# Small and whole products alternate in a step of causal linear attention: output between the two parts of the results, keys and heads turned between the fills

## The chip, the cores and the metric

One core of a Trainium2 chip. The metric is the device time of one execution in microseconds (us), median of the runs. A step of batch b is named by its chunk c = 0 to 7; batches are counted from 0 to 7.

## The reference

```python
xn = layernorm(x)                                   # x: 8 batches x 1024 tokens x 128
q, k, v = heads(xn @ Wq.T), heads(xn @ Wk.T), heads(xn @ Wv.T)   # 16 heads of 64
q, k = q / max_norm(q), k / max_norm(k)             # over the tokens of a batch
kv = cumsum(k[..., :, None] * v[..., None, :])      # causal: over the tokens
num = cumsum(v) + einsum(q, kv)
den = arange(1, n + 1) + einsum(q, cumsum(k))
attn = (num / den).reshape(b, n, 1024) @ Wo.T + bo
ffn = sum over the top 2 of 8 experts: (silu(xn @ gate) * (xn @ up)) @ down, weighted
out = x + attn + ffn
```

## The kernel before

All is float32, with the projections split into a high and a low part (three products each). The kernel has two main stages: attention with routing (up to about 976 us of the profiled span), and the experts' tiles with the final sum. The change touches the first stage alone.

A batch of 1024 tokens is 8 chunks of 128 tokens, and step g = 8b + c of the main loop does one chunk of attention for batch b, and beside it a share of the projections for batch b+1 (`more` is true but for the last batch). Each engine runs its own list, written out by hand, and they meet at semaphores. What PE (TensorE) does in a step, with the name used in the texts:

- the first part of the results, in `heads_from` up to its last `a_I` increment: the sums before each half chunk (`sel` x `VC`, L1273) and q times the state (L1281), 72 recorded products, nearly all 64x64. The second part (L1292): the masked scores times the values, 64 products. Both add up in the four banks "N".
- `transpose_x` (L1165, named xT) turns the normalised tokens, `values` (L1157 to L1159 with `Wvh`) makes v of chunk g+2, six products of 512 columns.
- `project` (L1327), named the output product: 16 whole products of the turned heads of chunk g-1 and Wo.
- `outer` (L1307): the state's increments of chunk g+1, 64 small products. `keys` (L1241): 16 turns of 64x64 for chunk g+2. `scores` (L1255): 64 small products for chunk g+2 (in step 0 also for g+1, in steps 6 and 7 partly none).
- `norms` (L1194): column norms of the squares; `fill` (L1157 to L1159 with `Wh`): q or k of the next batch for two chunks and four heads, six whole products; four fills a step, keys in even steps, queries in odd ones; `logits` in even steps.
- `turn` (L1317): 8 turns of the finished heads of chunk g.

What the others do. DVE (VectorE): `attended` (L880) adds the output product to x; `heads` (L847 to L856) divides num by den, 3 pieces twice; `x_lo` (L776, L779) in steps 0, 2, 4 and 5; `state` (L876); `mask` (L839); the statistics of a later batch (L752); `norm_max` (L795); `copy_fill` (L785), one for each fill; and the routing, of which `place_rows` (from L926) is in step 3 (step 1 in the last batch). ACT (ScalarE): `heads_out` (L591) copies the turned heads into numT, `x_hi` (L566), `values_out` (L585), `keys_out` (L580), `scale_q` (L598), `normalise`, and `square` (L574), one for each fill, which needs the fill that DVE has copied. POOL scatters the routed tokens; it waits for the second part's `a_N`.

What sets the order: each engine's list, and the eight PSUM banks. The banks go round: `psum_order` lists every job of PE that takes a bank, in the order of PE's list, and job n takes bank n mod 8. `wait_bank` makes it wait until job n-8 has been emptied, by the semaphore that `FREED` names. So a new order of the jobs also changes who waits for whom. `project(g-1)` waits for `numT`, two `heads_out` of chunk g-1 (`e_nT`). In ACT's list `heads_out(g-1)` is the first entry of step g:

```python
for g in range(C):
    ...
    if c > 0:
        heads_out(g - 1)
```

Step 7 of a batch has an order of its own (norms and fills first, project(g-1) and turn behind), which the change leaves alone, and so has step 0, where project(g-1) is the first job.

## Time and profile before

| | us |
|---|---|
| median of 3 runs | 1328.65 (1325.36 to 1331.25) |
| the profiled execution | 1329.19 |
| its span, first to last instruction | 1327.4 |
| mean granted TensorE clock | 0.974 |

Busy time is the time in which an engine has an instruction under way. In a timeline each row is a start, a duration, and the instruction; with "xN" it is N instructions put together, and the duration is their busy time or extent, in which neighbours overlap by a little. So a group's length is best read as the start of the next group minus its own. What stands in square brackets is the idle time ahead and what ended it; "issue" is a wait for nothing that the profile shows. A PE product of float32 that is no turn is recorded as two.

### The profile page before, as it was taken

To read this page: it belongs to the slowest core of one execution; us is meant where nothing else is said; L and a number is where in the kernel's file an instruction comes from. 1 tells how busy PE (TensorE), PEld (TensorE's weight loads), DVE (VectorE), ACT (ScalarE), POOL (GpSimd) and SP (SyncE) were. 2 spreads that over 40 slices of the span, in tenths; PEclk is the share of its full clock that TensorE was granted. 3 is DMA by queue.
4 is the path that set the end of the run, shared out by engine and by line. 5 is a ranking of instruction groups with operands and counts; after the bars stand their busy time and mean duration, and the time that the engine had idled before them with its cause. 6 is when DMAs were issued, how large, how long until landed. Compare 5 with 4: busy or idle time off the path is not lost.

```text
span 1327.4 us, 59258 instructions
## 1 busy us (share of the span) xinstructions
PE 1213.9 (91%) x23888; PEld 1072.6 (81%) x23889; DVE 940.6 (71%) x2662; ACT 708.8 (53%) x1683; POOL 366.6 (28%) x599
## 2 busy tenths in 40 slices
PE   6799999999999999999999999989969999999960
PEld 5588878878888887888788788878869999999950
DVE  6778778877877877787787768758755555556534
ACT  4466566656656664665666466545534444444420
POOL 5100111111211121111111111102745555555546
PEclk9899999999999999999999999999989999999985
DMA  5000000000000000000000000020122222222228
GB/s 214 2 4 6 11 12 12 15 11 12 15 12 11 12 16 10 12 14 13 12 11 12 15 12 14 12 95 16 43 78 63 62 60 64 60 64 60 62 70 346
DMA packets 36132, 54.59 MB, mean 41 GB/s; under 512 B 7504, under 2 KB 26608, under 8 KB 35664
## 3 DMA queue, kind: packets, MB, share of 16 engines
q1 hardware_dynamic: 25744, 29.02, 7.0%
q0 software_dynamic: 9024, 18.20, 4.1%
q8 instruction: 175, 2.87, 0.9%
q10 hardware_dynamic: 1152, 4.19, 0.8%
q14 instruction: 37, 0.30, 0.1%
HBM read 28.33 MB, written 23.06 MB: 39 GB/s over the span
## 4 chain that ended last, share of the span: by engine, by line
PE 80%; DVE 11%; issue 4%; DMA 1%; ACT 1%; POOL 1%; POOLq 0%; SPq 0%; DVEq 0%; ACTq 0%
PE bank L1157 10%; PE bank L1159 9%; PE bank L1158 9%; PE bank L1327 8%; PE bank L1434 7%; PE bank L1255 5%; PE bank L1307 5%; PE bank L1292 5%; PE bank L1281 4%; PE bank L1194 4%; PE bank L1427 3%; PE bank L1317 3%; PE bank L1241 3%; DVE qs L785 2%; PE bank L1273 2%
## 5 line engine op out<-in xcount | busy, mean ns | idle before, releaser
L478 POOL COPY xn<-meta 128x2 f32<-128x2 f32 x128 | 25.5, 199 | 727.6 <-PE bank L1292 726.6
L535 POOL DMA_INDIRECT expert_rows<-yt,wdi x136 | 132.5, 975 | 142.6 <-ACT yt L707 116.4
L1157 PE MATMUL bank<-xTh,Wh 128*128 128x256 f32 x512 | 153.5, 300 | 4.3 <-DVEq L812 2.5
L580 ACT ACTIVATE kn<-bank 128x512 f32<-128x512 f32 x128 | 69.5, 595 | 152.9 <-PE bank L1241 152.9
L598 ACT ACTIVATE qs<-qs,cvec 128x128 f32<-128x128 f32 x480 | 146.1, 395 | 0.6 <-DVE cvec L831 0.2
L1158 PE MATMUL bank<-xTh,Wl 128*128 128x256 f32 x512 | 146.3, 286 | 0.0
L1159 PE MATMUL bank<-xTl,Wh 128*128 128x256 f32 x512 | 146.3, 286 | 0.0
L1157 PEld LDWEIGHTS bank<-xTh,Wh 128*128 128x128 f32 x512 | 99.4, 194 | 52.5 <-issue 46.1
L1327 PEld LDWEIGHTS bank<-WoT,numT 128*128 128x128 f32 x1024 | 123.3, 194 | 16.0 <-issue 11.6
L482 POOL DMA_INDIRECT sorted_tokens<-xn,slot x128 | 125.4, 979 | 39.2 <-POOL xn L478 39.2
L1113 DVE TENSOR_TENSOR xtTl<-bank,xtTh 128x128 fp32r<-128x128 f32 x137 | 40.0, 292 | 129.4 <-ACT xtTh L702 118.9
L1327 PE MATMUL bank<-WoT,numT 128*128 128x128 f32 x1024 | 128.8, 280 | 0.8 <-ACT numT L591 0.8
L1434 PE MATMUL bank<-dn,aT 128*128 x828 | 119.5, 281 | 0.0
L585 ACT ACTIVATE vaug<-bank 128x512 f32<-128x512 f32 x128 | 75.3, 596 | 79.1 <-PE bank L1159 74.3
L707 ACT ACTIVATE yt<-bank,wd 128x128 f32<-128x128 f32 x138 | 50.7, 367 | 122.8 <-PE bank L1434 122.8
L839 DVE SCALAR_TENSOR_TENSOR A<-bank,causal 128x512 f32<-128x512 f32 x128 | 82.0, 686 | 48.1 <-PE bank L1255 48.1
L1157 PE MATMUL bank<-guh,xtTh 128*128 x272 | 111.8, 411 | 3.2 <-DVE xtTl L1113 1.6
L856 DVE TENSOR_TENSOR num<-bank,rden 64x256 f32<-64x256 f32 x256 | 108.2, 423 | 8.0
L1434 PEld LDWEIGHTS bank<-dn,aT 128*128 128x128 f32 x828 | 105.2, 192 | 6.8 <-issue 0.4
L574 ACT ACTIVATE sq<-ks 128x512 f32<-128x512 f32 x128 | 77.2, 630 | 62.0 <-DVE ks L785 55.2
L574 ACT ACTIVATE sq<-qs 128x512 f32<-128x512 f32 x128 | 77.5, 630 | 54.9 <-DVE qs L785 45.4
L1158 PEld LDWEIGHTS bank<-xTh,Wl 128*128 128x128 f32 x512 | 99.7, 195 | 0.0
(211 smaller groups left out, 2995.9 us busy)
## 6 DMA issues: line engine op xcount, KB each, us to landing
xt<-sorted_tokens SPq DMA_DIRECT2D x137, 66.0 KB
er<-expert_rows SPq DMA_DIRECT2D x16, 512.0 KB, 6.5
xa<-in_x SPq DMA_DIRECT2D x8, 512.0 KB, 11.4
out<-ot ACTq DMA_DIRECT2D x8, 512.0 KB, 6.2
gu<-in_gate_up_w SPq DMA_DIRECT2D x1, 2816.0 KB, 10.4
expert_rows<-yt,wdi POOLq DMA_INDIRECT x136
sorted_tokens<-xn,slot POOLq DMA_INDIRECT x128, 2.3
wraw<-in_wkq SPq DMA_DIRECT2D x2, 512.0 KB, 5.8
```

What stands on the lines that cost most here:

```text
L482: pool.indirect_dma_start(xs_d, bass.IndirectOffsetOnAxis(ap=slot[:, g % XR, k:k + 1], axis=0), xn[:, g % XR, :], None).then_inc(c_out[k][ ...
L535: pool.indirect_dma_start(ys_d, bass.IndirectOffsetOnAxis(ap=wdi[:, r:r + 1], axis=0), yt[:, r, :], None).then_inc(f_sc[r], 16)
L574: act.activation(sq[:, f % 4], src[:, G % NCP, 2 * (f % 4):2 * (f % 4) + 2, :].rearrange("p h i -> p (h i)"), ACT.Square).then_inc(e_sq, 1)
L585: act.activation(vaug[:, g % 2, par, :, 0:DH], pbank("V", g, par)[:].rearrange("p (h e) -> p h e", e=DH), ACT.Copy).then_inc(e_v, 1)
L598: last = act.activation(q_, q_, ACT.Copy, scale=cvec[:, p:p + 1])
L839: dve.scalar_tensor_tensor(A[:, g % 2, par], pbank("S", g, par)[:].rearrange("p (h i) -> p h i", i=DH), 1.0, causal[:].unsqueeze(1).broadc ...
L856: last = dve.tensor_tensor(num[halves(t), 4 * hg:4 * hg + 4, 1, :], v[halves(1 - t), :, 0:DH], rden[halves(1 - t), hg, 1].unsqueeze(2).bro ...
L1157: pe.matmul(dst, ah, bh, start=start, stop=False)
L1158: pe.matmul(dst, al, bh, start=False, stop=False)
L1159: return pe.matmul(dst, ah, bl, start=False, stop=stop)
L1327: last = pe.matmul(pbank("O", g)[:, 0:D], numT[:, p, :], WoT[:, p, :], start=(p == 0), stop=(p == HP - 1))
L1434: last = pe.matmul(bank[6 + s][:, 0:D], aT[:, s, t, :], dn[:, t, bass.ds(ex, 1), :].rearrange("p a f -> p (a f)"), start=(t == 0), stop=(t ...
```

## The change

PE's list of steps 0 to 6 (and all of the last batch) is put in another order, and the lists of ACT, DVE and the banks' order with it. `heads_from` becomes two functions. The new order of PE in a step: first part, project(g-1) (in step 0 it stays the very first), second part, values, xT, outer, sums (step 6), scores, rank, norms, fills 1 and 2, keys, fill 3, turn, fill 4, logits. ACT takes values_out ahead of x_hi, and keys_out between the second and the third square instead of ahead of scale_q. DVE takes attended(g-1) ahead of heads(g).

```diff
--- before.py
+++ after.py
@@ -300,20 +300,18 @@
                     yield from uses_KT(g + 2)
                     yield from uses_S(g + 1)
                     continue
+                if c > 0:
+                    yield ("O", g - 1)
+                if g + 2 < C:
+                    yield from uses_V(g + 2)
                 if c in (0, 2, 4) and more:
                     yield from uses_x(G)
-                if g + 2 < C:
-                    yield from uses_V(g + 2)
                 if c == 5 and more:
                     yield from uses_x(G + 1)
+                if g + 1 < C:
+                    yield from uses_D(g + 1)
                 if c == 6 and more:
                     yield ("VC", b + 1)
-                if c > 0:
-                    yield ("O", g - 1)
-                if g + 1 < C:
-                    yield from uses_D(g + 1)
-                if g + 2 < C:
-                    yield from uses_KT(g + 2)
                 if c == 0:
                     yield from uses_S(g + 1)
                 if c < CB - 2:
@@ -323,10 +321,16 @@
                 if more:
                     if c > 0:
                         yield from uses_norm(G - 1 + c % 2, 1 - c % 2)
-                    yield from uses_fills(G, c % 2)
+                    yield from uses_fills(G, c % 2)[:2]
+                if g + 2 < C:
+                    yield from uses_KT(g + 2)
+                if more:
+                    yield from uses_fills(G, c % 2)[2:3]
+                yield from uses_T(g)
+                if more:
+                    yield from uses_fills(G, c % 2)[3:]
                     if c % 2 == 0:
                         yield from uses_logits(G)
-                yield from uses_T(g)
             yield ("O", C - 1)
 
         JOBS = list(psum_order())
@@ -662,17 +666,15 @@
                     scale_q(b + 1, 1)
                     scale_q(b + 1, 2)
                     continue
+                if g + 2 < C:
+                    values_out(g + 2)
                 if c in (0, 2, 4) and more:
                     x_hi(G)
-                if g + 2 < C:
-                    values_out(g + 2)
                 if c == 5 and more:
                     x_hi(G + 1)
                 if c == rank_at(b):
                     act.wait_ge(s_mm, b + 1)
                     act.activation(mm[:], mm[:], ACT.Exp).then_inc(s_exp, 1)
-                if g + 2 < C:
-                    keys_out(g + 2)
                 if c + 3 < CB:
                     scale_q(b, c + 3)
                 if c == 5 and b < B - 2:
@@ -684,7 +686,12 @@
                     normalise(CB * (b + 1) + n)
                     normalise(CB * (b + 1) + n + 1)
                 if more:
-                    for f in range(4):
+                    for f in range(2):
+                        square(G, 4 * (c % 2) + f)
+                if g + 2 < C:
+                    keys_out(g + 2)
+                if more:
+                    for f in range(2, 4):
                         square(G, 4 * (c % 2) + f)
                 if b == B - 1 and c >= 6:
                     if c == 6:
@@ -1039,7 +1046,7 @@
             for g in range(C):
                 b, c = g // CB, g % CB
                 G, more = NCP * (b + 1) + c // 2, b < B - 1
-                if c == 0 and g > 0:
+                if g > 0 and c < CB - 1 or b == B - 1:
                     attended(g - 1)
                 heads(g)
                 if c == CB - 1 and more:
@@ -1058,8 +1065,6 @@
                 if c == 5 and more:
                     x_lo(G + 1)
                     values_before(b + 1)
-                if c > 0:
-                    attended(g - 1)
                 if g + 1 < C:
                     state(g + 1)
                 if c == 6 and more:
@@ -1256,12 +1261,11 @@
                                              qs[halves(par), j, p, w], start=True, stop=True)
                 last.then_inc(a_S, 1)
 
-            def heads_from(g):
+            def at_(g, hg, par, t, i):
+                return pbank("N", g, hg, par)[halves(t ^ par), V1 * i:V1 * i + V1]
+
+            def from_past(g):
                 b, c = g // CB, g % CB
-
-                def at_(hg, par, t, i):
-                    return pbank("N", g, hg, par)[halves(t ^ par), V1 * i:V1 * i + V1]
-
                 for hg in range(2):
                     for par in range(2):
                         wait_bank(pe, "N", g, hg, par)
@@ -1278,9 +1282,11 @@
                                 continue
                             for par in range(2):
                                 j, w = tokens(g, t)
-                                last = pe.matmul(at_(hg, par, t, i), qs[halves(par), j, 4 * hg + i, w],
+                                last = pe.matmul(at_(g, hg, par, t, i), qs[halves(par), j, 4 * hg + i, w],
                                                  st[halves(par), (2 * c + t) % 4, 4 * hg + i, :], start=False, stop=False)
                     last.then_inc(a_I, 1)
+
+            def from_chunk(g):
                 pe.wait_ge(e_A, 2 * g + 2)
                 pe.wait_ge(e_v, 2 * g + 2)
                 for hg in range(2):
@@ -1289,7 +1295,7 @@
                         for t in range(2):
                             for par in range(2):
                                 r = halves(t)
-                                last = pe.matmul(at_(hg, par, t, i), A[r, g % 2, par, 4 * hg + i, :], vaug[r, g % 2, par, 4 * hg + i, :],
+                                last = pe.matmul(at_(g, hg, par, t, i), A[r, g % 2, par, 4 * hg + i, :], vaug[r, g % 2, par, 4 * hg + i, :],
                                                  start=False, stop=(i == 3))
                     last.then_inc(a_N, 1)
 
@@ -1357,8 +1363,9 @@
                 G, more = NCP * (b + 1) + c // 2, b < B - 1
                 if c == 0 and g > 0:
                     project(g - 1)
-                heads_from(g)
+                from_past(g)
                 if c == CB - 1 and more:
+                    from_chunk(g)
                     norms(G, 0)
                     for f in range(4, 8):
                         fill(G, f)
@@ -1371,20 +1378,19 @@
                     keys(g + 2)
                     scores(g + 1)
                     continue
+                if c > 0:
+                    project(g - 1)
+                from_chunk(g)
+                if g + 2 < C:
+                    values(g + 2)
                 if c in (0, 2, 4) and more:
                     transpose_x(G)
-                if g + 2 < C:
-                    values(g + 2)
                 if c == 5 and more:
                     transpose_x(G + 1)
+                if g + 1 < C:
+                    outer(g + 1)
                 if c == 6 and more:
                     sums(b + 1)
-                if c > 0:
-                    project(g - 1)
-                if g + 1 < C:
-                    outer(g + 1)
-                if g + 2 < C:
-                    keys(g + 2)
                 if c == 0:
                     scores(g + 1)
                 if c < CB - 2:
@@ -1394,11 +1400,17 @@
                 if more:
                     if c > 0:
                         norms(G - 1 + c % 2, 1 - c % 2)
-                    for f in range(4):
+                    for f in range(2):
                         fill(G, 4 * (c % 2) + f)
+                if g + 2 < C:
+                    keys(g + 2)
+                if more:
+                    fill(G, 4 * (c % 2) + 2)
+                turn(g)
+                if more:
+                    fill(G, 4 * (c % 2) + 3)
                     if c % 2 == 0:
                         logits(G)
-                turn(g)
             project(C - 1)
             pe.wait_ge(e_y, C)
```

## Rows read from the trace of the kernel before

**Rows 1.** The page of the profile: busy time by engine; the last chain by engine.

```profile
PE 1213.9 (91%) x23888; PEld 1072.6 (81%) x23889; DVE 940.6 (71%) x2662; ACT 708.8 (53%) x1683; POOL 366.6 (28%) x599
...
PE 80%; DVE 11%; issue 4%; DMA 1%; ACT 1%; POOL 1%; POOLq 0%; SPq 0%; DVEq 0%; ACTq 0%
```

**Rows 2.** Timeline of PE, step 2 of batch 4; start us, us, what.

```profile
567.31 1.31 PE L1292 MATMUL bank<-vaug,A 64*64 64x65 f32 x64
...
570.22 1.95 PE L1327 MATMUL bank<-WoT,numT 128*128 128x128 f32 x16
572.10 1.16 PE L1307 MATMUL bank<-vaug,kn 64*64 64x65 f32 x64
573.19 0.71 PE L1241 MATMUL bank<-ident,ks 64*128 64x64 f32 x16
573.83 1.16 PE L1255 MATMUL bank<-qs,ks 64*64 64x64 f32 x64
574.92 1.07 PE L1194 MATMUL bank<-sq,nsel 128*32 128x512 f32 x8
...
579.48 1.09 PE L1317 MATMUL bank<-ident,num 128*128 128x128 f32 x8
```

**Rows 3.** Timeline of DVE in the same step.

```profile
568.07 0.25 DVE L847 RECIPROCAL rden<-bank 128x4 f32<-128x4 f32 x2
...
571.24 0.43 DVE L776 TENSOR_TENSOR xTl<-bank,xTh 128x256 fp32r<-128x256 f32 x1
...
572.86 1.57 DVE L876 TENSOR_TENSOR st<-bank,st 128x260 f32<-128x260 f32 x4 [0.37 <-PE bank L1307]
575.06 1.29 DVE L839 SCALAR_TENSOR_TENSOR A<-bank,causal 128x512 f32<-128x512 f32 x2 [0.63 <-PE bank L1255]
...
577.25 2.53 DVE L785 COPY ks<-bank 128x512 f32<-128x512 f32 x4
```

**Rows 4.** Timeline of ACT in the same step and into the next.

```profile
573.95 1.09 ACT L580 ACTIVATE kn<-bank 128x512 f32<-128x512 f32 x2 [2.93 <-PE bank L1241]
...
577.97 2.48 ACT L574 ACTIVATE sq<-ks 128x512 f32<-128x512 f32 x4 [0.61 <-DVE ks L785]
580.36 1.06 ACT L591 ACTIVATE numT<-bank 128x512 f32<-128x512 f32 x2
```

**Rows 5.** Timeline of PE: starts of steps 1 and 6 of batch 4, step 1 of batch 5.

```profile
552.79 0.30 PE L1273 MATMUL bank<-VC,sel 64*64 64x260 bf16 x4
...
622.06 0.30 PE L1273 MATMUL bank<-VC,sel 64*64 64x260 bf16 x4
...
668.40 0.30 PE L1273 MATMUL bank<-VC,sel 64*64 64x260 bf16 x4
```

**Rows 6.** Timeline of DVE: step 3 of batch 4, then step 0 of batch 5.

```profile
590.26 0.16 DVE L926 TENSOR_TENSOR t<-bank,run 128x8 f32<-128x8 f32 x1
...
592.56 0.48 DVE L752 BATCH_NORM_STATS2 bns<-xa 128x6 f32<-128x128 f32 x2
...
667.07 2.47 DVE L785 COPY ks<-bank 128x512 f32<-128x512 f32 x4
```

**Rows 7.** Timeline, last batch: masks of step 0, second part of step 1.

```profile
907.26 2.48 DVE L839 SCALAR_TENSOR_TENSOR A<-bank,causal 128x512 f32<-128x512 f32 x4
...
909.22 1.13 PE L1292 MATMUL bank<-vaug,A 64*64 64x65 f32 x64
```

**Rows 8.** Waits of PE, longest first in total: us, times, longest.

```profile
PE bank L1292 <- issue: 9.5, 10, 1.2
```

**Rows 9.** The page's DMA queues: packets, MB, share.

```profile
q8 instruction: 175, 2.87, 0.9%
```

**Rows 10.** Stretches: busy us of PE, PEld, DVE, ACT, POOL; granted clock, DMA.

```profile
66.00:67.50 1.50, 0.00 (x0) 0.03 (x1) 0.74 (x2) 1.42 (x5) 0.00 (x0) 0.99 0.00 0
68.50:71.00 2.50, 2.50 (x103) 2.49 (x95) 1.46 (x3) 1.20 (x5) 0.00 (x0) 0.52 0.03 7
906.90:908.60 1.70, 0.12 (x9) 0.00 (x0) 1.63 (x5) 0.10 (x1) 0.00 (x0) 1.00 0.00 0
```

## The prediction

> **What bounds the kernel now.** I read the page first, for the engine on which the last chain runs: PE carries it for 80% of the span, and DVE, the next, for 11% [rows 1]. So I went to PE's timeline, one step at a time. In the middle of a batch the groups follow each other without a hole [rows 2]: PE is the bound, and five steps (1 to 5 of batch 4) take 622.06 - 552.79 = 69.3 us, 13.9 each [rows 5]. Then I read DVE and ACT in that same step, for what each does between a chunk's results and the output product that uses them, because the change moves the output product (project), the keys and the turn, and those hang on DVE and ACT. DVE goes through its whole list from 568.07 to the last fill copy with only short waits [rows 3]; ACT squares the fills right behind it and only then copies the turned heads out [rows 4]. The reader is to see that the copy of the turned heads (580.36 to 581.4) runs beside the first part of the next step's results, and that project comes 2.9 us behind the start of the second part (567.31 to 570.22), so today nothing waits for that copy.
>
> The third thing I looked for was stops without a releaser inside the groups of small products: 10 of them, 9.5 us, in the second part of the results alone [rows 8].
>
> **The change, part by part.** No instruction is added or removed; the count of each group stays. I price it by the new order of the three engines.
>
> *The loop that closes.* In steps 1 to 6, project(g-1) now stands directly behind the first part of the results, and the second part behind it. DVE's heads(g) needs that second part. Everything DVE does in the step stands behind heads(g), the copies of the fills too. ACT squares each copied fill, has keys_out between the second and the third, and takes heads_out(g) after the fourth. project(g) waits for heads_out(g). So one step is now a closed round through three engines. For step 2, counted from the start of project:
> - project 1.9 (570.22 to 572.10), with up to 0.1 for a switch of array shape: 2.0. DVE starts 0.76 after the second part starts (567.31 to 568.07): **2.75** [rows 2, 3].
> - heads 3.17 (568.07 to 571.24), x_lo 0.8, state 1.6, mask, statistics and norm_max 2.2 (575.06 to 577.25), two copies at 0.61 each: the second fill is out at **11.8** [rows 3]. DVE waits for nothing here: outer and scores end by 7.7 on PE, even with outer's second half held until heads has freed its bank at 6.
> - ACT: square 0.6, keys_out 1.0, the third square 0.6: **14.05**. The fourth needs the fourth fill, which PE makes behind turn, at 13.5, and DVE copies by 14.35; square to 15.0; heads_out 1.05; 0.1 to PE: **16.1** [rows 4].
>
> PE's own work in this step is 14.4, so it now waits, once before project and in some steps before the second half of the first part, whose banks are the ones keys_out empties. Steps 4 and 5 are like step 2: 16.1 each. Step 1 has no x_lo: the loop is 0.8 shorter on DVE, and the fourth fill limits: 15.6. Step 3 has no x_lo but place_rows, 2.3 us on DVE (590.26 to 592.56) [rows 6]: 17.3. Sum 81.2 against 69.3: **+12.0 a batch**.
>
> *Step 0.* project stands first there in both. DVE's copies began at 667.07; scores no longer stands behind the keys, which waited there for a bank until x_lo, so I take 0.6 off: second copy out at 667.7, square 668.3, keys_out 669.3, two squares 670.5, heads_out 671.6, project of step 1 at 671.7, against the start of that step at 668.4 [rows 5, 6]: **+3.3**, within 2.5 and 4.
>
> *Step 6 and 7.* Step 7's order is not changed. I take -0.5 for the way from project of step 6 into it, between -1 and +1.
>
> Seven batches have this form: 7 x (12.0 + 3.3 - 0.5) = +103.6. Batch 6 has no statistics for a later one: -2.
>
> *The last batch* has no fills. Its step 1 began its second part at 909.22, just as the masks of step 0 ended (907.26 + 2.4) [rows 7]. The first part's second half waits for those masks' banks; project now comes between, so the second part starts 3 us later. After it a step is project, second part, values, outer, scores, keys, turn, first part, with heads_out inside: 10.3, against 9.5 and its stops. In all **+5**, from 0 to +8.
>
> *The stops.* The instruction queue brings 175 packets of 2.87 MB, 16.4 KB each [rows 9], and by the program's list the stops stand 256 instructions or a multiple apart, in runs of small products. The first and second parts were one such run, 136 products in 2.2 us; now project parts them. In the timeline I count six stops in steps 1 to 6 (at 127, 319, 477, 669, 705 and 829 us), about 1.3 us each: **-8**. Runs of steps 0 and 7 stay as long as they were. The Trainium skill, Runtime: NRT & Kernel Launch, Instruction fetch mechanics, also has the stream come in blocks of 256 instructions, but holds the fetch to be hidden behind the execution. The rows with 9.5 us [rows 8] speak against that here; by the page this term would be 0.
>
> *Switches of shape.* Small and whole products now alternate four times a step instead of two. Outer, entered from whole products, takes 1.09 for 64, and scores, entered from small ones, 1.09 too [rows 2]: a switch shows at most 0.1 us. PE has slack in the new step, so only the one in project counts, and it is in the 2.0. By the Trainium skill, TensorEngine Tiling (Array Packing), Key Properties, a change of the tiling mode drains TensorE, which speaks against this change; the trace bounds that drain at 0.1 us.
>
> **Sum**, on the profiled execution's own 1329.2 (its span and what lies around it; the median is 0.5 below): 103.6 - 2 + 5 - 8 = +99, so **1428 us**. Each loop term has gaps between engines of 0.05 to 0.1 us that I read but may have miscounted; 0.7 us a step either way on 42 steps is 30.
>
> **Rivals.**
> 1. *The pauses let TensorE's clock fall.* After 1.5 us without a product (66.0 to 67.5, and thin work ahead) the granted clock was 0.52 in 68.5 to 71.0; after 1.6 us at 906.9 to 908.6 it stayed at 1.00 [rows 10]. The new pauses are 0.9 to 1.8 us, longest in steps 0 and 3. Falling there, project and the second part (2.9 us) take twice as long inside the loop: 14 x 2.9 = +41, 1469. Chance 0.12: PE stays busy for 85% of each step.
> 2. *Faster: PE stays the bound.* Place: DVE's list between heads and the second fill copy. If it shrank to what PE leaves, by 1.8 us a step, project would never wait. Then only the gains count: stops -8, the keys' wait of 0.75 in seven steps 0, -5, and about -4 in the last batch: 1312. It decides from a loop below 13.9. For it: DVE is busy 71% only [rows 1]. Against it: what counts is the order, not the share, and the list of 9 us is read off one stretch. Chance 0.06.
> 3. *It does not matter:* the loop closes now and then only, and its waits, with the switches, eat the gains: 1325 to 1335. Chance 0.04.
> 4. *The loop is much looser than read,* halved by something that runs ahead: +50, 1379. Chance 0.06.
>
> The forecast has 0.72.
>
> **Numbers.** The range 1385 to 1470 holds the forecast with its 30 and most of rival 1; rivals 2 to 4 and the rest lie outside. No change means within 0.5%, 6.6 us, about what a measurement of this kernel can tell. Faster 0.06, same 0.04, slower 0.90.
>
> **What would show it.** Right: PE waiting before project for numT in every step 1 to 6, about 1 us; steps 1 to 5 at 15.5 to 17.3 us, step 3 the longest; PE's share of the span down, its busy time the same; ACT's heads_out starting after the next step's first part; no stop in the second part of steps 1 to 6. Wrong step: squares or copies that end ahead of the turn; outer held longer than to 6. Wrong altogether: PE without holes in the middle of a batch, or a granted clock under 0.95 over the steps.

## The result and the profile after

The changed kernel takes 1429.1 us (median of 9 runs, 1421.6 to 1436.0) against 1327.9 us (median of 10, 1325.4 to 1331.3). The ratio is 1.0765, with a 95% interval of 1.0739 to 1.079: slower by 101 us. The profiled execution has a span of 1427.2 us against 1327.4.

The page of the changed kernel, busy time and last chain, to be held against [rows 1]:

```profile
PE 1252.4 (88%) x23888; PEld 1090.9 (76%) x23889; DVE 934.6 (65%) x2662; ACT 698.0 (49%) x1683; POOL 365.3 (26%) x599
...
PE 57%; DVE 25%; ACT 7%; issue 6%; POOL 2%; DMA 2%; POOLq 0%; SPq 0%; DVEq 0%; ACTq 0%
```

The instruction counts are the same. PE no longer carries 80% of the last chain but 57%, with DVE and ACT at 32% together. PE's busy time grew too, by 38.5 us, where the prediction had it the same; the page's group of the output product alone went from 128.8 to 140.2.

The waits of the changed kernel (us in total, times, longest), the second part of the results now being L1298 where it was L1292 in [rows 8]:

```profile
PE bank L1333 <- ACT numT L595: 45.1, 44, 1.3
...
PE bank L1313 <- DVE num L863: 9.3, 21, 0.5
PE bank L1277 <- DVE ks L792: 7.1, 10, 1.0
...
PE bank L1277 <- ACT kn L584: 5.8, 7, 0.9
...
PE bank L1298 <- issue: 1.8, 1, 1.8
```

The first line is the new one: 44 times the output product waits for the turned heads. In the trace of before it waited 0.8 us in all. Three smaller waits follow, of the state's products (L1313) and of the first part (L1277) for banks. The stops in the second part went from 9.5 us in ten to one of 1.8. But others came up elsewhere. In the first stage the waits put down to "issue" make 21.4 us before and 18.0 after, with the pause of step 0 and that of the first batch's start left out: in the scores there were seven, 10.5 us, and now there are twelve, 11.9 us.

PE's timeline in step 2 of batch 4, start, duration, and in brackets the wait ahead (against [rows 2]):

```profile
621.56 2.02 PE L1333 MATMUL bank<-WoT,numT 128*128 128x128 f32 x16 [1.23 <-ACT numT L595]
623.51 1.17 PE L1298 MATMUL bank<-vaug,A 64*64 64x65 f32 x64
...
626.42 0.70 PE L1313 MATMUL bank<-vaug,kn 64*64 64x65 f32 x32
627.56 0.70 PE L1313 MATMUL bank<-vaug,kn 64*64 64x65 f32 x32 [0.44 <-DVE num L863]
...
633.99 0.36 PE L1162 MATMUL bank<-xTh,Wh 128*128 128x256 f32 x1
...
637.45 2.02 PE L1333 MATMUL bank<-WoT,numT 128*128 128x128 f32 x16 [0.67 <-ACT numT L595]
```

From one output product to the next this step takes 15.89 us. Through batch 4, steps 1 to 5 take 15.3, 15.9, 17.0, 16.2 and 15.9 us, and in most batches 15.33, 15.88, 16.79, 15.90 and 15.89, together 79.8, where the kernel before, read by the same starts, has 13.5, 14.0, 14.0, 14.2 and 14.4, 70.1. A whole batch, from the output product of step 0 to the next one, takes 129.2 and 129.1 us in batches 3 and 4, against 116.8 and 116.9; in the other four of batches 1 to 6 it takes 130.8 to 133.7.

The same step on DVE (against [rows 3]):

```profile
624.28 0.25 DVE L854 RECIPROCAL rden<-bank 128x4 f32<-128x4 f32 x2 [0.37 <-PE bank L1298]
...
631.63 1.28 DVE L792 COPY ks<-bank 128x512 f32<-128x512 f32 x2
633.40 0.69 DVE L792 COPY ks<-bank 128x512 f32<-128x512 f32 x1 [0.48 <-PE bank L1164]
634.98 0.69 DVE L792 COPY ks<-bank 128x512 f32<-128x512 f32 x1 [0.89 <-PE bank L1164]
```

and on ACT (against [rows 4]):

```profile
632.35 1.23 ACT L578 ACTIVATE sq<-ks 128x512 f32<-128x512 f32 x2 [2.84 <-DVE ks L792]
633.49 1.07 ACT L584 ACTIVATE kn<-bank 128x512 f32<-128x512 f32 x2
634.44 0.63 ACT L578 ACTIVATE sq<-ks 128x512 f32<-128x512 f32 x1
635.71 0.63 ACT L578 ACTIVATE sq<-ks 128x512 f32<-128x512 f32 x1 [0.64 <-DVE ks L792]
636.25 1.06 ACT L595 ACTIVATE numT<-bank 128x512 f32<-128x512 f32 x2
```

Read them upwards from the wait. The output product starts at 637.45, when the second numT copy is out. ACT started those copies right after the fourth square. The fourth square waited for DVE's copy of the fourth fill (634.98), and that copy waited 0.89 us for PE itself, whose fourth fill runs from 633.99 to 634.94. So the round is closed, but in this step it runs through PE's own list for most of its length. Near its start it passes through DVE's numerators, for which the state's products wait 0.44 us, and its tail, from the end of the fourth fill, is on DVE and ACT: copy 0.69, square 0.63, two numT copies 1.06. The reader should keep the 0.48 and 0.89 in mind; the prediction had DVE without a pause there.

Step 3 is another matter. On DVE and then on ACT, up to the output product at 654.48:

```profile
649.41 2.47 DVE L792 COPY qs<-bank 128x512 f32<-128x512 f32 x4
...
652.21 1.15 ACT L578 ACTIVATE sq<-qs 128x512 f32<-128x512 f32 x2
653.25 1.08 ACT L595 ACTIVATE numT<-bank 128x512 f32<-128x512 f32 x2
```

The four copies follow each other without a pause, and so do the squares behind the keys' copy. With place_rows in it, DVE's list is the longer way here, and the round goes over it and ACT, as the prediction had it.

### The profile page after: what moved, and what is told of

Read it like the earlier page. It is cut to its first block, busy times and chain, and to the rows that moved or that the text cites. A ratio compares the mean times of both kernels' runs of the same rounds, so it can differ in the third digit from the quotient of the medians.

```text
span 1427.2 us, 59258 instructions
## 1 busy us (share of the span) xinstructions
PE 1252.4 (88%) x23888; PEld 1090.9 (76%) x23889; DVE 934.6 (65%) x2662; ACT 698.0 (49%) x1683; POOL 365.3 (26%) x599
## 4 chain that ended last, share of the span: by engine, by line
PE 57%; DVE 25%; ACT 7%; issue 6%; POOL 2%; DMA 2%; POOLq 0%; SPq 0%; DVEq 0%; ACTq 0%
PE bank L1333 9%; PE bank L1162 7%; PE bank L1446 6%; DVE num L863 6%; PE bank L1164 6%; PE bank L1163 6%; PE bank L1260 4%; PE bank L1199 3%; PE bank L1298 3%; ACT numT L595 3%; ACT sq L578 3%; PE bank L1439 3%; DVE num L859 3%; PE bank L1313 2%; DVE qs L792 2%
## 5 line engine op out<-in xcount | busy, mean ns | idle before, releaser
L1333 PE MATMUL bank<-WoT,numT 128*128 128x128 f32 x1024 | 140.2, 294 | 45.6 <-ACT numT L595 45.1
L1333 PEld LDWEIGHTS bank<-WoT,numT 128*128 128x128 f32 x1024 | 128.9, 204 | 57.4 <-issue 36.0
L1162 PE MATMUL bank<-xTh,Wh 128*128 128x256 f32 x512 | 163.3, 319 | 4.8 <-DVEq L819 2.5
L1162 PEld LDWEIGHTS bank<-xTh,Wh 128*128 128x128 f32 x512 | 99.2, 194 | 59.5 <-issue 38.5
L887 DVE TENSOR_TENSOR xa<-bank,xa 128x128 f32<-128x128 f32 x64 | 18.6, 291 | 168.5 <-PE bank L1333 168.5
L1164 PEld LDWEIGHTS bank<-xTl,Wh 128*128 128x128 f32 x512 | 99.5, 194 | 0.0
```

The costliest lines, as they stand in the source:

```text
L1162: pe.matmul(dst, ah, bh, start=start, stop=False)
L1164: return pe.matmul(dst, ah, bl, start=False, stop=stop)
L1333: last = pe.matmul(pbank("O", g)[:, 0:D], numT[:, p, :], WoT[:, p, :], start=(p == 0), stop=(p == HP - 1))
```

## The experiments

Each kernel ran against the kernel before on the same chip; a ratio is given with its 95% interval. Kernels that start from the changed one are compared with its 1429 us (1.0765), those from the kernel before with 1.

**1. The output between the two parts, and nothing else.** DVE's attended goes ahead of heads with it.

```diff
@@ heads_from, between the first and the second part @@
+                if c > 0 and not (c == CB - 1 and b < B - 1):
+                    project(g - 1)
@@ main loop, ahead of outer @@
-                if c > 0:
-                    project(g - 1)
```

> The kernel before with one thing moved: the output of the group before stands between the two parts of the results (and ScalarE's copy of the attended rows ahead of the head copies); keys, turn and values stay where they were, so the fills follow each other as before. Loop theory (the output waits for the numerators that the step's own second part, VectorE and ScalarE have just made, and the next second part waits for the output): the loop of the changed kernel less the keys' and turns' part of it, worked out as 14.2, 14.85, 16.35, 15.1 and 14.9 us for steps 1 to 5 of a batch, 75.4 against 70.1 before; TensorE waits for the transposed numerators ahead of every output; in all about 1385 us (1370 to 1395). Switch theory (the cost lies in the changes of tile shape and in keys and turn standing between the fills): this kernel has none of these, so about 1330 us.

Measured: 1395.8 us, 1.0524 (1.0495 to 1.0554). PE waits for numT 33 times, 33.5 us. The steps take 14.3, 15.3, 16.6, 15.4 to 17.0 and 15.0 us. So two thirds of the loss come with the output alone; 11 us more than I expected. Step 2 is 0.5 us longer than worked out, but most of it is step 4, and there it is the clock. The output product of step 4 stands behind a pause of 2.1 us in six of the seven batches, 1.9 in the other, and in six the granted clock fell with it. In batch 4:

```profile
635.20 3.08 PE L1327 MATMUL bank<-WoT,numT 128*128 128x128 f32 x16 [2.10 <-ACT numT L591]
...
635.20:638.80 3.60, 3.60 (x36) 3.38 (x40) 0.29 (x1) 0.00 (x0) 0.00 (x0) 0.60 0.02 5
```

The second row is busy us by engine, then the granted clock, 0.60. These six steps take 16.4 to 17.0 us. In batch 2 the clock stayed at 1.00 behind the same pause, and the step takes 15.4, near the 15.1 expected. That makes about 8 of the 11 us.

**2. Keys and turn between the fills, the output back at its old place.** From the changed kernel; DVE's attended goes back too:

```diff
-                if c > 0:
-                    project(g - 1)
                 from_chunk(g)
...
+                if c > 0:
+                    project(g - 1)
                 if g + 1 < C:
                     outer(g + 1)
```

> The changed kernel with the output and the attended copies put back to where they stand in the kernel before; keys and turn remain between the fills. Loop theory: no loop is closed, TensorE stays the bound, the waits for the transposed numerators are gone, about 1325 us (1318 to 1340), of which some 5 us come from the step 0 wait of the keys (0.76 us in each batch) that scores ahead of keys take away. Switch theory: most of the loss of the changed kernel stays, 1380 us or more. Clock theory: the clock falls in pauses of the output wait, so without these it is as in the kernel before, 0.97, and the time about 1330 us.

Measured: 1343.3 us, 1.0139 (1.0112 to 1.0165). No wait for numT is left, yet it is slower than before by 16 us, where I had expected no loss. PE's timeline in step 3 of batch 4 of this kernel shows a pause in the middle of the first part:

```profile
600.39 0.66 PE L1287 MATMUL bank<-st,qs 64*64 64x65 f32 x32
601.92 0.30 PE L1279 MATMUL bank<-VC,sel 64*64 64x260 bf16 x4 [0.87 <-ACT kn L584]
```

and ACT in the same step:

```profile
599.62 1.23 ACT L578 ACTIVATE sq<-qs 128x512 f32<-128x512 f32 x2 [3.88 <-DVE qs L792]
600.75 1.07 ACT L584 ACTIVATE kn<-bank 128x512 f32<-128x512 f32 x2
```

ACT idled 3.9 us for DVE, which is late in step 3 behind place_rows, and the finished keys (PE turned them from 596.96 to 597.60) stood behind those two squares. Their bank was the one that the first part needed next. If this is a mishap of ACT's order, it can be tested:

**3. The same with the keys' copy ahead of all squares.**

```diff
-                if more:
-                    for f in range(2):
-                        square(G, 4 * (c % 2) + f)
                 if g + 2 < C:
                     keys_out(g + 2)
                 if more:
-                    for f in range(2, 4):
+                    for f in range(4):
                         square(G, 4 * (c % 2) + f)
```

> The kernel of the run with the turns alone (keys and turn between the fills, 1343 us) with ScalarE's keys copy ahead of all four squares instead of behind two. In that run step 3 of each batch paused 0.87 us for it, since ScalarE's first two squares waited for VectorE's fill copies, late behind the rows' places, with the finished keys standing behind them. If that is what the turns cost: 7 times 0.87 less, 1337 us (1333 to 1341), with the 0.85 us pause of step 6 left. If the changes of shape are the cost, or another wait takes this one's place: 1343 within 3.

Measured: 1323.3 us, 0.9983 (0.9966 to 0.9999): 20 us less than experiment 2. In place of the wait, ACT now has, in step 3 of batch 4,

```profile
581.79 1.09 ACT L584 ACTIVATE kn<-bank 128x512 f32<-128x512 f32 x2 [2.19 <-PE bank L1245]
583.75 2.42 ACT L578 ACTIVATE sq<-qs 128x512 f32<-128x512 f32 x4 [0.87 <-DVE qs L789]
```

Step 3 fell from 14.97 to about 13.95 us, step 4 from 14.5 to 14.15, and step 6, whose pause of 0.85 I had thought to be another one, by 0.9 (20.9 to 20.0). The profile had put that pause down to DVE's ks copy, which ended 0.06 us before PE went on; the copy of the first half of the keys, which frees the bank, ended at about 644.6 too, and only its move took the pause away. So keys and turn between the fills cost little by themselves, and the price was one place in ACT's list, 20 us. How little this run alone does not say: the kernel also has the token transposes behind the values, which is worth 5.1 us (experiment 8), so the 0.9983 can hide a cost of 2 to 3 us.

**4. The changed kernel, with the numT copies ahead of the last two squares.** They leave their place at the head of ACT's next step.

```diff
                 if g + 2 < C:
                     keys_out(g + 2)
+                if g < C - 1:
+                    heads_out(g)
                 if more:
                     for f in range(2, 4):
```

> The changed kernel with one move on ScalarE: the copy that hands TensorE the transposed numerators stands right behind the keys' copy, ahead of the third and fourth square, so two squares leave the path from the numerators to the output. Loop theory: steps 1 to 5 take 13.9, 15.1, 16.05, 15.1 and 15.1 us in place of 15.3, 15.9, 16.8, 15.9 and 15.9, 5 to 6 us less in a batch, about 1388 us (1375 to 1400) in all, the wait ahead of the output shrinks. Switch theory and clock theory: TensorE's own order is unchanged, so 1429 us within 5.

Measured: 1382.5 us, 1.0412 (1.0391 to 1.0432), 47 us less than the changed kernel. The steps take 14.0, 15.2, 15.8, 15.2 and 14.6 us. The page's line of the output product:

```profile
L1333 PE MATMUL bank<-WoT,numT 128*128 128x128 f32 x1024 | 135.3, 287 | 4.5 <-ACT numT L595 4.4
```

PE's order is unchanged, and the wait for numT fell from 45.1 to 4.4 us: the time came back from ACT's order alone. About 6 of the 47 us are the clock, which no longer falls at any output product of steps 1 to 6 (see rival 1 below).

**5. The changed kernel, with the output of two groups back.** numT gets two buffers, and every output product comes a step later, at the same place; the last batch ends with two of them in a row. Some small tensors were moved in SBUF to make room.

```diff
-        numT = place("numT", [P, HP, P])
+        numT = place("numT", [P, 2, HP, P])
...
-                    project(g - 1)
+                    project(g - 2)
```

> The changed kernel with its order of kinds on TensorE untouched, but the output that stands between the two parts is that of two groups back: two buffers of transposed numerators, every output and attended copy one step later (and at the end of the last batch two outputs in a row); a few small tensors moved in SBUF to make room. The changes of tile shape, the keys and turn between the fills and the number of instructions are those of the changed kernel. Loop theory: the numerators were ready a whole step before, no loop is closed; what is left is what the turns alone cost, so 1343 us (1330 to 1350). Switch theory or clock theory (the pauses of the output apart): the time stays with the order of kinds, 1429 us, or at least above 1400. If the loop goes through the second part in some other way than through the numerators (the output's bank, the attended copy), it stays near 1429 too.

Measured: 1383.2 us, 1.0409 (1.0378 to 1.0439). It gives back 46 us, as much as experiment 4, but it does not come down to the 1343 us of experiment 2. With no loop through numT, its steps take 14.05, 15.3, 15.4, 15.3 and 14.6 us, against 13.6, 13.9, 15.0, 14.5 and 13.4 in experiment 2. So the order has a price of 40 us of its own. One part shows as a wait, in step 2 of batch 4:

```profile
602.91 0.70 PE L1315 MATMUL bank<-vaug,kn 64*64 64x65 f32 x32
604.06 0.70 PE L1315 MATMUL bank<-vaug,kn 64*64 64x65 f32 x32 [0.46 <-DVE num L864]
```

The state's products wait for the last bank of the numerators, which DVE needs until 4 us after the second part starts. In the kernel before the output product, 1.9 us, stood in this gap and covered it. It comes to 9.4 us in 21 waits. PE's busy time is 22.1 us above that of experiment 2 (1241.9 against 1219.8), and 3.4 us of waits for numT are left in the first steps of a batch. These make 35 of the 43 us between the two spans. In the rest are four waits of the turn for DVE's numerators at the end of the last batch, 3.5 us, and the stop ahead of the second stage, 10.0 us for 4.9, which have nothing to do with the steps. From start to start the state's products take 1.64 us in step 2 and 1.28 in step 3 of batch 4, their waits included, against 0.99 and 0.98 in experiment 2: half of the 40 us. In step 2 the first part takes 1.28 for 1.18, the output 1.98 for 1.88, the second part 1.10 for 1.03 and the token transposes 0.31 for 0.21.

**6. The kernel before, with the state's products ahead of the output.**

```diff
+                if g + 1 < C:
+                    outer(g + 1)
                 if c == 6 and more:
                     sums(b + 1)
                 if c > 0:
                     project(g - 1)
-                if g + 1 < C:
-                    outer(g + 1)
```

> The kernel before with one swap: in a step the outer products (the state's) stand ahead of the output instead of behind it, so the output no longer lies between the second part of the results and the outer products, as in the changed kernel; nothing stands between the two parts. In the run with the output a step later, where no output waits, the outer products of even steps still paused 0.44 us for the bank of the numerators, 4.04 us after the start of the second part, and those of odd steps took 0.2 to 0.3 us more than before. Bank theory (the output, 1.88 us, covers VectorE's numerators in the kernel before, and this cover is lost where it is moved ahead): the same pauses show here, 3 times 0.45 and 3 times 0.2 us a batch, and the change of shape twice more (0.1 us a step), so 1340 us (1334 to 1346). If the pauses belong to the output between the parts itself: 1328 within 4.

Measured: 1346.3 us, 1.0152 (1.0124 to 1.018). The size is near, but the reason is not the one expected: there is no pause of 0.44 us. In this kernel the output's bank no longer lies between the numerators' banks and the state's, so the state's four take the banks one place earlier. What is left are borders between small and whole products. Step 5 of batch 4:

```profile
623.45 0.38 PE L1165 MATMUL bank<-ident,xn 128*128 128x128 f32 x2
623.76 1.17 PE L1307 MATMUL bank<-vaug,kn 64*64 64x65 f32 x64
624.86 2.05 PE L1327 MATMUL bank<-WoT,numT 128*128 128x128 f32 x16
626.84 0.71 PE L1241 MATMUL bank<-ident,ks 64*128 64x64 f32 x16
627.68 1.16 PE L1255 MATMUL bank<-qs,ks 64*64 64x64 f32 x64
```

From start to start, the token transposes take 0.31 us here and 0.22 before, the output 1.98 and 1.88, the keys 0.84 and 0.64: 0.39 us in all, and steps 1 to 5 are 0.3 to 0.5 us longer. The keys' 0.2 holds 0.13 us without a product ahead of the scores, perhaps a short wait for a bank, so a border is 0.1 us where it can be read by itself. Steps 1 to 5 of seven batches make 14 of the 20 us. The rest is in step 0, a microsecond longer in the mean, and in the last batch, 2.8 us, less 0.6 in most of the steps 6; I did not attribute it. The Trainium skill, TensorEngine Tiling (Array Packing), Key Properties, has TensorE drain at a change of the tiling mode. The trace agrees, with about 0.1 us a border.

**7. One more VectorE copy, at two places.** First ahead of the four fill copies of the changed kernel, in steps 1 to 5 of seven batches:

```diff
+                    if 1 <= c <= 5:
+                        link(dve.tensor_copy(yv[:].rearrange("p h e -> p (h e)"), bob[:].unsqueeze(1).broadcast_to([P, 4, D])))
                     for f in range(4):
                         copy_fill(G, 4 * (c % 2) + f)
```

> The changed kernel with one more VectorE copy (128x512, some 0.3 to 0.7 us) ahead of the copies of the fills in steps 1 to 5 of seven batches, 35 in all. VectorE is busy 65% of the span. Loop theory: these copies stand on the loop between the numerators and the squares, so each costs its whole duration: 10 to 24 us more than 1429. Switch theory, clock theory or TensorE as the bound: a VectorE that idles a third of the time hides them, 1429 within 5.

Measured: 1431.6 us, 1.08 (1.0761 to 1.0838); the interval overlaps that of the changed kernel. DVE in step 2 of batch 4:

```profile
631.21 0.41 DVE L1094 COPY yv<-bob 128x512 f32<-128x512 f32 x1
631.65 2.00 DVE L792 COPY ks<-bank 128x512 f32<-128x512 f32 x3
634.54 0.69 DVE L792 COPY ks<-bank 128x512 f32<-128x512 f32 x1 [0.89 <-PE bank L1166]
```

The extra 0.41 us went into the pause of 0.48 ahead of the third copy; the fourth copy waits 0.89 us for PE as ever. Only step 3 grew, by 0.45 us, since there DVE has no pause. So in the other steps the copies of the first three fills are not on the round. Then the copy of the last fill, made twice, in the changed kernel:

```diff
+                if again:
+                    link(dve.tensor_copy(dst[:, G % NCP, 2 * (f % 4):2 * (f % 4) + 2, :].rearrange("p h i -> p (h i)"),
+                                         pbank("f", G, f)[:]))
...
-                        copy_fill(G, 4 * (c % 2) + f)
+                        copy_fill(G, 4 * (c % 2) + f, f == 3 and 1 <= c <= 5)
```

> The changed kernel with VectorE's copy of the last of the four fills made twice in steps 1 to 5 of seven batches (35 copies of 0.69 us and a link more). A copy put ahead of all four (the run with more on VectorE) cost nearly nothing, 2.5 us for 35, since VectorE then waited for the fills itself. Tail theory (the loop runs through TensorE itself, from the output to the last fill, and then through the copy of that fill, its square and the copies of the numerators back to the output): this one is on the loop and costs its whole length, 35 times 0.7 to 0.8, 1455 us (1445 to 1462), with longer waits ahead of every output. If VectorE's part of the loop has slack here too: 1429 to 1434.

Measured: 1452.4 us, 1.0938 (1.0899 to 1.0977), 23 us more than the changed kernel. In steps 1, 2, 4 and 5 a step is 0.72 us longer (16.05 for 15.33, 16.6 for 15.9), in step 3 not at all, where ACT still has squares in hand when the fourth copy ends: 28 times 0.72 is 20, and the clock, below, took some more. DVE in step 2 of batch 4, and PE at the output product that ends it:

```profile
657.58 0.69 DVE L793 COPY ks<-bank 128x512 f32<-128x512 f32 x1 [0.90 <-PE bank L1167]
658.30 0.69 DVE L795 COPY ks<-bank 128x512 f32<-128x512 f32 x1
```

```profile
660.77 0.55 PE L1336 MATMUL bank<-WoT,numT 128*128 128x128 f32 x2 [1.39 <-ACT numT L595]
```

The wait of 0.67 ahead of the output has become 1.39. And the same 35 copies in the kernel before:

> The kernel before with the same 35 copies made twice. There the output stands 2.7 us behind the end of ScalarE's copies of the numerators (609.7 to 612.4 us in its trace), so by the tail theory there is slack for them: 1327 to 1332 us. If TensorE waits for VectorE in the kernel before as well, 35 times 0.7 us: 1350.

Measured: 1326.8 us, 0.9999 (0.9987 to 1.0011). The same copy shows there in step 3 alone, 14.5 us for 14.0, and not in the whole, and it costs its whole length in the changed kernel. That is the loop, seen from outside.

**8. The pause of step 0.** The kernel before pauses 0.72 to 0.77 us in step 0 of seven batches ahead of the keys. First, scores ahead of them there:

```diff
-                if g + 2 < C:
+                if g + 2 < C and c > 0:
                     keys(g + 2)
                 if c == 0:
                     scores(g + 1)
...
+                if c == 0:
+                    keys(g + 2)
```

> The kernel before with scores ahead of keys in the first step of a batch alone. The wait of the keys of that step for the bank of the previous heads (0.76 us, once in a batch) should go: if nothing takes its place, 7 times 0.75 us less, about 1323 us against 1328; if the time of that step is set by VectorE's numerators and not by this wait, no difference (1328 within 1).

Measured: 1329.0 us, 1.0019 (1.0008 to 1.0031). The pause stayed and took the scores:

```profile
660.25 1.16 PE L1309 MATMUL bank<-vaug,kn 64*64 64x65 f32 x64
662.18 1.03 PE L1257 MATMUL bank<-qs,ks 64*64 64x64 f32 x54 [0.77 <-issue]
```

A bank belongs to a place in the order, not to a kind of job: whoever comes eighth behind the token transposes gets their bank. Then the transposes themselves, behind the values, with ACT's x_hi behind values_out:

```diff
-                if c in (0, 2, 4) and more:
-                    transpose_x(G)
                 if g + 2 < C:
                     values(g + 2)
+                if c in (0, 2, 4) and more:
+                    transpose_x(G)
```

> The kernel before with one thing changed: the transposes of the tokens stand behind the values (and ScalarE's copy of them behind the values' copies), as in the changed kernel. The 0.76 us pause of step 0 was seen in keys, and with scores in their place in scores: so it belongs to the eighth bank behind that of the token transposes, which VectorE frees late. Behind the values the bank comes round three jobs later, and the pause should go: 7 times 0.76, 1322 us against 1327 (1320 to 1325). If the step is set by something else behind the pause: 1327 within 1.

Measured: 1322.4 us, 0.9965 (0.9951 to 0.9979), 5.1 us less where 5.3 were expected. It is faster than the kernel before and the changed one. Between it and experiment 3 (0.9983) the intervals overlap, so which of the two is the faster is not shown.

**9. Norms between the two parts,** on top of that, with DVE's maximum of them ahead of heads:

```diff
+                if 0 < c < CB - 1 and b < B - 1:
+                    norms(NCP * (b + 1) + c // 2 - 1 + c % 2, 1 - c % 2)
                 pe.wait_ge(e_A, 2 * g + 2)
```

> The kernel of the run with the tokens behind the values, and the norms (8 products of 128x512, about 1 us) between the two parts of the results in steps 1 to 6, with VectorE's maximum of them ahead of its work on the numerators. They wait for nothing that the step makes, so no loop is closed. If a stretch of long instructions between the two dense parts is what takes the instruction stops away (six of them, 5.8 us, in the second parts of steps 1 to 6 of the kernel before): about 5 us less than the run with the tokens behind the values, 1317 us (1313 to 1321). If the stops only move to another dense part: no less than that run. If VectorE's earlier maximum (0.5 us ahead of the masks and numerators) comes into the path: 7 times 5 times some tenths more, 1325 to 1335.

Measured: 1341.4 us, 1.0102 (1.0079 to 1.0125), where 1317 was expected. The stops in the second part of steps 1 to 6 did go in the seven batches, but the norms wait for squares, above all in step 3, where place_rows makes DVE late:

```profile
606.36 0.30 PE L1273 MATMUL bank<-VC,sel 64*64 64x260 bf16 x4 [0.65 <-DVE qs L785]
606.47 0.66 PE L1281 MATMUL bank<-st,qs 64*64 64x65 f32 x32
608.26 1.06 PE L1194 MATMUL bank<-sq,nsel 128*32 128x512 f32 x8 [1.13 <-ACT sq L574]
```

These waits make 16.5 us in the whole kernel, against 7.2 in the kernel before. DVE's earlier maximum may have its share in the rest of the 19 us; that was not taken apart. The theory that they wait for nothing of the step was wrong: they want the squares of the step before, and these end just then.

## Why the prediction was right, and where it was not

**The sign and the mechanism: right.** The output between the two parts closes a round, PE waits for numT in every step from 1 to 6 of the seven batches, 0.7 to 1.3 us, and step 3 is the longest where the clock stays up. In step 2 the numT copies start 0.8 us after the next step's first part has started, though not behind its end. Experiments 4, 5 and 7 show the round from three sides: shortened on ACT it gives 47 us back, opened 46, lengthened by 0.7 us on its tail it costs 0.72 a step. The 1428 against 1429.1 is in part luck, as the sizes below show.

**The step that failed: "DVE waits for nothing here".** It holds in step 3, and fails in steps 1, 2, 4 and 5. The prediction led the round through DVE's list to the second copy at 11.8, on over ACT to 14.05, and took PE's fourth fill in for the last leg alone. In step 2 the second copy is out at 11.35, and then DVE idles 0.48 and 0.89 us for fills, and a copy put ahead of them is free (experiment 7). What sets these steps is PE's list with the tail behind it: output, second part, the numerators on DVE that free the bank at 6.0 (as forecast), then state, scores, norms, keys, turn and four fills. The fourth fill is out at 13.38, copied at 14.11, squared at 14.78, numT at 15.75 and the output at 15.89, for the 13.5, 14.35, 15.0, 16.05 and 16.1 of the prediction.

The five steps are 15.3, 15.9, 16.8, 15.9 and 15.9 for 15.6, 16.1, 17.3, 16.1 and 16.1, which is 1.4 us less. Another 0.8 comes from the 69.3 us before: they run from first part to first part, and the output products of the same steps stand 70.1 apart. So the five steps are +9.7 a batch, not +12.0 (81.2 - 69.3 is 11.9). Steps 6, 7 and 0 together gave +2.5 to +3.7, by the stops that fall into them, where +2.8 stood.

**The switches of shape: the size right, the reasoning wrong.** Each border shows 0.1 us as read. But "PE has slack in the new step, so only the one in project counts" fell with the step above: where PE's own list is on the round, every border counts, and so does the 0.44 us wait for the numerators' bank. Experiment 5 has the price of the new order with the loop open, 40 us, half of it in the state's products. The prediction had 0.1 a step for it; it saw the hold of the state's products and priced it at nothing.

**The keys' place in ACT's list: not priced.** Behind two squares it costs 20 us in the kernel with the turns alone (experiments 2 and 3). That moving it would help inside the changed kernel was not tried.

**The stops: the place right, the size wrong.** None is left in the second part of steps 1 to 6. But the prediction took 1.3 us for each of six. Five stood there in the seven batches, of 0.5 to 1.2 us, 4.9 together (the sixth, near 705 us, is 0.3 us in the norms), and others came up: from batch 0's first output product to that of the last batch's step 0 all stops make 16.6 us before and 14.5 after. That the stops are the fetch of instructions, the two traces bear out by their times. All 20 stops before and all 18 after end 2.2 to 3.0 us behind the start of a 16.4 KB packet on the instruction queue. Such packets come every 4.9 and 5.6 us in the median, and of the waits of PE that have a releaser 0 of 28 and 11 of 106 end in that interval. The Trainium skill, Runtime: NRT & Kernel Launch, Instruction fetch mechanics, has the instruction fetch hidden behind the execution. The 21.4 us of stops before and the 18.0 after do not agree with that.

**The last batch** took 7.1 us more, from the output product in its step 0 to the last one of all, where +5 stood.

**The clock, rival 1: half right.** The granted clock of the whole fell only from 0.974 to 0.966. But it does fall behind a few of the new pauses. Two stretches behind a pause of 1.2 us in the changed kernel, busy us by engine, then the granted clock:

```profile
346.10:349.70 3.60, 3.60 (x20) 3.38 (x20) 0.00 (x0) 0.00 (x0) 0.00 (x0) 0.53 0.02 5
606.20:609.30 3.10, 3.06 (x81) 2.90 (x81) 0.64 (x4) 0.00 (x0) 0.18 (x1) 1.00 0.02 5
```

In the first, 16 products took 3.55 us instead of 1.95; the clock was nearly all the time at the lower of its two levels, 1.2 GHz. That happened at four of the 42 output products of steps 1 to 6 in the seven batches, for about 1.0 to 1.6 us each, so some 6 us with what stood behind them.

The pauses of 1.3 to 2.0 us in experiment 7, the last copy twice, brought eight such output products in the seven batches with fills:

```profile
642.90:647.50 4.60, 4.58 (x80) 4.33 (x80) 1.01 (x5) 0.00 (x0) 0.31 (x2) 0.63 0.01 4
660.80:665.40 4.60, 4.60 (x81) 4.31 (x81) 0.97 (x6) 0.00 (x0) 0.18 (x1) 0.63 0.00 0
```

The length of the pause alone does not order them: in this kernel it was three of 14 behind 1.96 us, two of 14 behind 1.39 and three of seven behind 1.28, and in experiment 1 six of seven behind 1.9 to 2.1. Between two pauses of the same length one is punished and one is not; what decides is open.

**Why the sum came out all the same.** From batch 0's first output product to that of the last batch's step 0 the prediction's terms make 103.6 - 2 - 8 = 93.6 us, and 92.8 were measured. The five steps were 16 us too high over seven batches, the stops gave 2 us and not 8, and the 6 us of the clock had no term. These errors cancel, and that is luck.

**Where the 101 us went:** by the chain of kernels before, turns alone, output a step later, changed: +16, +40 and +46. The first is one place in ACT's list, 20 us, less what the token transposes behind the values give back in step 0. The second is PE's own order and banks, with some 8 us of other things in it (experiment 5). The third is the loop, with the 6 us of the clock that its pauses brought. The parts depend on the order in which they are taken: the output between the parts costs 69 us alone (experiment 1, some 8 of them the clock) and 86 on top of the turns.

## What to carry to other kernels

Before a consumer is moved ahead of its producer's neighbours, write the whole round down, and ask on each of its stretches which engine really sets the pace: a list without idle time in the kernel before need not stay so in the new order. Then look at the last few instructions of the round, because a copy that stands behind others on a half-idle engine is the cheapest thing to move: here two squares were worth 47 us and one keys' copy 20. Two lists can be nearly as long as each other, and a step with more work on one engine then has its round somewhere else, as step 3 here. What stood in the gap that is closed may have covered something else as well; here the output product covered the numerators' release of a bank. In a ring of buffers a wait belongs to the place in the order, so swapping two jobs behind it moves the wait and does not remove it.

## What the runs showed that I had not expected

- A border between small and whole products costs 0.1 us on TensorE (experiment 6), nothing alone, but with what came with it two more a step made five steps of seven batches 14 us longer.
- TensorE's granted clock fell to 0.53 after a pause of 1.2 us at 346.1, and stayed at 1.00 after one of 1.16 at 606.2, with the same list ahead. After pauses of 1.9 to 2.1 us it fell six times in seven (experiment 1).
- Stops that the profile puts down to nothing left one group and came up in others: 9.5 us less 1.8 in the second part, but only 3.4 us less in the whole first stage. Each of them ends 2.2 to 3.0 us behind a packet on the instruction queue.
- A DVE copy of 128x512 out of SBUF, from a row repeated four times, took 0.41 us, and one out of a bank 0.69.
- A pause named after one engine can belong to another whose work ended at nearly the same time: the 0.85 us of step 6 stood under DVE's ks copy and went with ACT's keys copy.
